# Differential attention layer: coefficient product of the second softmax on GpSimd and one 512-wide addition on VectorE, in place of four fused operations on VectorE

## What was changed

VectorE still makes the coefficients c2 (128x4). The product c2 * e2 for all four heads becomes one 512-wide operation on GpSimd, which comes in its order after the two additions of the rotation. VectorE waits for it and adds e1 in one 512-wide operation. The signal `q_sq`, which this layer did not use, goes from GpSimd to VectorE.

```diff
                         nc.vector.tensor_tensor(B.c2[:, 0:4], B.c1[:, 0:4], B.rs[:, 0:4], ALU.mult).then_inc(coef2.sem, 1)
-                        dve.wait_ge(*coef2(2 * (s - 2) + 1))
-                        for b in range(4):
-                            m = nc.vector.scalar_tensor_tensor(out=p4(1)[:, b * P:(b + 1) * P], in0=p4(1)[:, b * P:(b + 1) * P],
-                                                               scalar=B.c2[:, b:b + 1], in1=p4(0)[:, b * P:(b + 1) * P],
-                                                               op0=ALU.mult, op1=ALU.add)
-                        m.then_inc(u_ready.sem, 1)
+                        dve.wait_ge(*q_sq(s - 1))
+                        nc.vector.tensor_tensor(p4(1), p4(1), p4(0), ALU.add).then_inc(u_ready.sem, 1)
...
+                if on(2) and diff:
+                    h = (g - 2) % N
+                    p2 = B.p[:, h % 2, 1, :].rearrange("p (b k) -> p b k", b=4)
+                    pool.wait_ge(*coef2(2 * (s - 2) + 1))
+                    nc.gpsimd.tensor_tensor(p2, p2, B.c2[:, 0:4].unsqueeze(2).broadcast_to([P, 4, P]),
+                                            ALU.mult).then_inc(q_sq.sem, 1)
...
-        made.update({u_ready: G, relued: G, coef: G, coef2: 2 * G, k_rs: G, chip.folded: 1})
+        made.update({q_sq: G, u_ready: G, relued: G, coef: G, coef2: 2 * G, k_rs: G, chip.folded: 1})
```

## What the kernel has to compute

```python
def _L1_attn_ref(x, Wq, Wk, Wv, Wo, lam):      # 16 heads, 4 kv heads, head dim 128, two halves of 64
    ...                                        # q, k, v projected; q and k rotated (rope)
    q1, q2 = (q[..., :SUB], q[..., SUB:])
    k1, k2 = (k[..., :SUB], k[..., SUB:])
    scale = 1.0 / jnp.sqrt(jnp.float32(SUB))
    s1 = jnp.einsum('bhqd,bhkd->bhqk', q1, k1) * scale
    s2 = jnp.einsum('bhqd,bhkd->bhqk', q2, k2) * scale
    ...                                        # causal window of 64
    a1 = jax.nn.softmax(s1.astype(jnp.float32), axis=-1).astype(x.dtype)
    a2 = jax.nn.softmax(s2.astype(jnp.float32), axis=-1).astype(x.dtype)
    diff = jax.nn.relu(a1 - lam[None, :, None, None] * a2)
    diff = diff / (jnp.sum(diff, axis=-1, keepdims=True) + 1e-06)
    out = jnp.einsum('bhqk,bhkd->bhqd', diff, v)
    out = out.transpose(0, 2, 1, 3).reshape(B, S, N_HEADS * HEAD_DIM)
    return out @ Wo
...
    x = _layernorm(x + _L1_attn_ref(x, ...), axis=-1)
```

## Baseline

| what | value |
|---|---|
| time, three runs | 3180.74, 3181.8, 3621.71 us; median 3181.8 |
| the profiled execution | 3184.91 us, span 3183.1 us |
| operations of line 774 (the four of a step) | 256, from 2094.9 to 2632.0 us of the span |
| a step in 2200 to 2543 us | 41 steps in 343 us, 8.37 us each |
| busy in 2200 to 2370 us (170 us) | PE 153.28, DVE 142.91, ACT 125.46, POOL 39.31 us |
| granted TensorE clock there | 0.97 of full speed |

### One profiled run, no edit

The page is one execution under the profiler, slowest core; times in us unless marked ns, Lnnn a source line. Parts: engine busy times, 40 slices in busy tenths (PEclk is TensorE's granted clock), DMA queues, the critical chain, the costliest instruction groups (busy, mean ns, idle before and its releaser), DMA issues. The chain is left out here.

```text
span 3183.1 us, 57778 instructions
## 1 busy us (share of the span) xinstructions
PE 2644.1 (83%) x18978; PEld 2279.0 (72%) x18978; DVE 2078.1 (65%) x5263; ACT 1619.3 (51%) x5751; POOL 779.1 (24%) x867
## 2 busy tenths in 40 slices
PE   2221999999799999968999999778998888999967
PEld 1011899999577777746888877667877777999944
DVE  4875566666677777765555555578888874555544
ACT  3321677776555556542222222267777775555531
POOL 0614333333233333332111121012222210001010
PEclk8555999999899999988999999879999999999988
DMA  5012200000000000020000000000000001000000
GB/s 201 20 35 60 79 5 5 5 3 4 1 1 0 0 0 0 0 95 11 20 20 22 27 20 20 20 34 1 0 0 0 0 0 34 5 7 5 5 1 26
DMA packets 29466, 62.82 MB, mean 20 GB/s; under 512 B 4909, under 2 KB 22480, under 8 KB 27224
## 3 DMA queue, kind: packets, MB, share of 16 engines
q1 hardware_dynamic: 26328, 56.21, 5.0%
q0 software_dynamic: 3072, 5.78, 0.6%
HBM read 54.89 MB, written 9.70 MB: 20 GB/s over the span
## 5 line engine op out<-in xcount | busy, mean ns | idle before, releaser
L561 ACT ACTIVATE p<-bank,nm 128x128 f32<-128x128 f32 x1280 | 450.2, 384 | 34.9 <-DVE nm L713 34.3
L874 POOL TENSOR_TENSOR work<-work 128x512 f32<-128x512 f32 x128 | 162.8, 1272 | 746.7 <-DVE work L658 746.7
L1278 ACT ACTIVATE weights_a<-bank 128x512 f32<-128x512 f32 x128 | 76.5, 598 | 430.2 <-PE bank L1238 430.2
L146 PE MATMUL bank<-weights_b_r,qko_r 128*128 128x256 f32 x1792 | 289.8, 290 | 0.0
L561 ACT ACTIVATION_READ_ACCUMULATOR p<-bank,nm 128x1 f32 x1280 | 287.9, 225 | 0.0
L386 PE MATMUL bank<-ident,p 128*128 128x128 f32 x1280 | 202.7, 281 | 69.4 <-DVE p L761 29.4
L703 DVE TENSOR_REDUCE nmr<-bank 128x4 f32<-128x512 f32 x384 | 250.7, 680 | 9.8 <-PE bank L369 7.9
L471 PE MATMUL bank<-work,weights_a 128*128 128x128 f32 x2048 | 251.2, 276 | 1.2 <-ACT qko L592 0.7
L471 PEld LDWEIGHTS bank<-work,weights_a 128*128 128x128 f32 x2048 | 245.9, 193 | 7.6 <-ACT qko L592 0.9
L146 PEld LDWEIGHTS bank<-weights_b_r,qko_r 128*128 128x128 f32 x1792 | 243.5, 192 | 0.6 <-DVE qko_r L697 0.4
L1320 DVE TENSOR_TENSOR weights_a<-weights_a,bank 128x512 f32<-128x512 f32 x128 | 88.0, 688 | 233.7 <-ACT weights_a L1278 233.6
(11 more groups left out here) (356 smaller groups left out, 7012.5 us busy)
## 6 DMA issues: line engine op xcount, KB each, us to landing
weights_a<-l0f_experts_in SPq DMA_DIRECT2D x16, 768.0 KB, 4.1
weights_b<-l0a_wg_in SPq DMA_DIRECT2D x1, 2304.0 KB, 9.2
X<-x_in SPq DMA_DIRECT2D x1, 2048.0 KB, 16.5
weights_a<-l0x_wq_in SPq DMA_DIRECT2D x1, 2048.0 KB, 12.6
weights_a<-l0x_wo_in SPq DMA_DIRECT2D x2, 1024.0 KB, 19.3
work<-ctxT_in SPq DMA_DIRECT2D x32, 64.0 KB, 1.9
work<-ctx_in SPq DMA_DIRECT2D x32, 64.0 KB, 1.8
weights_b<-l0f_wq_in SPq DMA_DIRECT2D x1, 2048.0 KB, 9.4
```

Of the source, the lines that this page charges most:

```text
L146: mm = nc.tensor.matmul(out, x, y, start=(first and n == 0), stop=(last and n == len(ops) - 1), **kw)
L561: e = nc.scalar.activation(B.p[:, h % 2, a, b * P:(b + 1) * P], PSs[a][:, b * P:(b + 1) * P], ACT.Exp, bias=B.nm[:, j:j + 1], scale=sc, ac ...
L874: nc.gpsimd.tensor_tensor(B.qr[:, :], B.t1[:, :], B.t2[:, :], ALU.add).then_inc(q_roped.sem, 1)
```

## Expected

It took the chain from c2 to u to be paid in full in each of 64 steps: 1.94 us against 1.17, 0.8 more, 64 x 0.8 = 51 us over 3183, forecast as 3233 us, range 3214 to 3252.

## Measured

The kernel now needs 1.3% more time.

| | before | after |
|---|---|---|
| median time | 3183.4 us (3180.7 to 3190.2) | 3225.8 us (3222.0 to 3228.4, 4 runs) |
| span of the profiled execution | 3183.1 us | 3219.8 us |
| ratio of the times | | 1.0129, 95% interval 1.0117 to 1.0142 |
| VectorE busy over the span | 2078.1 us | 2046.9 us |
| GpSimd busy over the span | 779.1 us | 846.5 us |

The kernel became 42 us slower, 1.3%. The last two lines of the table are worked out from the timelines: from the end of the 128x4 operation that makes c2 (L771) to the end of the operation that makes u, and between the starts of L771 in successive steps.

What follows compares the result with a forecast made beforehand.

Steps and rivals of the forecast that it cites:

- the size and sign: Whole kernel: 3233 us, 1.6% slower; chances: faster by over 2% 0.01, within 2% 0.79, slower by over 2% 0.20.
- The chain is paid in full: Differential layer, 64 steps: neither ScalarE nor VectorE has slack, so whatever lies between c2 and u is paid in full.
- The step that was mis-sized: From c2 to u: product 1.05 us, two handovers of 0.1, addition 0.69; 1.94 against 1.17, 0.8 us more a step.
- The step that named too many engines: Differential layer: ScalarE (Relu, copies, exponentials) and VectorE (row maxima) both lack slack and go on only when u is made.
- The rival: Differential layer: TensorE, 90% busy, sets the pace and absorbs the longer chain; time stays at 3183 us; no separate chance.

## Looking back

### Why the prediction of the size and sign held, and which term was off

**Main cause.** The change made the kernel 42 us slower (3183.4 to 3225.8 us, ratio 1.0129, interval 1.0117 to 1.0142) because it lengthened a chain that every one of the 64 steps of the differential layer pays in full: from the coefficients c2 to u, the input of ScalarE's Relu. The chain went from 1.175 to 1.845 us, 0.67 us more; 64 x 0.67 is 43 us. Step by step, 55 of the 63 distances from one c2 to the next are longer by 0.65 to 0.69 us, seven by 0.41 to 0.60, and one is 0.24 shorter; the mean is 0.63 us, 39.8 us from the first c2 to the last.

**The chain is paid in full.** The prediction held that whatever lies between c2 and u is paid in full, and read this from ScalarE's wait for u (1.83 us in every step) and from VectorE waiting almost nowhere for TensorE's scores (0.7 us in 41 steps). Five kernels show it as a line (us; means of c2 to u and of a step):

```
                                         c2 to u   step     time
before                                   1.175     8.515    3183.4
product and addition both on VectorE     1.451     8.784    3202.5
product on GpSimd (the change)           1.845     9.147    3225.8
fused, unused GpSimd product beside it   1.991     9.295    3235.3
product twice on GpSimd                  2.961    10.286    3298.8
```

From the first line to the last the chain grows by 1.786 us and the step by 1.771, with no bend; in each kernel the step becomes longer by 94 to 99% of what c2 to u does. Which engine lengthens it does not matter. The way back to the next c2 goes through ScalarE's Relu, its copies and its exponentials: in 32 of the 64 steps of the kernel before, VectorE's first operation for c2 waits for the last of them, and in the other 32 it comes straight behind VectorE's own operations.

**Two parts of the 42 us.** With both operations on VectorE the kernel took 3202.5 us: 18 to 19 us come from the split of one fused pass, whose four operations overlap, into two dependent ones (1.45 against 1.18 us). The other 23 us come from GpSimd, whose 512-wide product takes 1.04 us where VectorE's takes 0.69, and from one handover more.

**The step that was mis-sized.** The prediction put the difference at 0.8 us a step, 51 us; it was 0.67, 43 us. The length of the product was estimated well (1.05 against 1.041 measured), but each handover between engines was taken as 0.1 us, 0.2 together; they measured 0.08 from VectorE to GpSimd and 0.04 back. That is 0.08 us, and rounding 0.77 up to 0.8 made most of the rest: 64 x 0.13 is 8 us, about the difference between the 51 us forecast and the 42 measured.

**The step that named too many engines.** The prediction held that ScalarE and VectorE both have no slack, VectorE because it hardly waited for the scores. But VectorE did wait in the kernel before, for ScalarE: for its squares of the layer norm (L601), its copy of x (L516) and its exponentials (L561); total us, times, longest:

```profile
DVE ve L803 <- ACT junk L601: 18.4, 10, 1.8
DVE xT_lo L680 <- ACT xT_hi L516: 16.6, 10, 1.7
...
DVE rs L766 <- ACT p L561: 9.5, 21, 0.5
```

That is 44.5 us from 2200 to 2543 us, 1.1 us a step. And of the two engines, it is ScalarE's wait that the time follows. With the addition left out (the result is then not the layer's), so that ScalarE took GpSimd's product directly and VectorE went on after c2 without waiting, VectorE was busy 1.1 us a step less than before the change, and the kernel took 3183.2 us, the time before (ratio 0.9988, 0.9976 to 1.0000). The chain to ScalarE was then 1.12 us in place of 1.175, and the step shorter by just that difference (0.06 us). VectorE's busy time, which the change cut by 31 us in all, was worth nothing by itself; the work that follows u comes back to VectorE through ScalarE's Relu and copies. Whether a delay of VectorE alone, with ScalarE served on time, would cost anything was not tried.

**The rival.** TensorE, busy 90% of this stage, could have set the pace and hidden the chain. It did not: the smallest lengthening, 0.28 us with both operations on VectorE, already made the step 0.27 us longer, and with a second GpSimd product on the path the kernel took 3298.8 us, 73 us over the changed one, as much as the added 1.12 us in 64 steps gives (71 us). The share of busy time said nothing here; that VectorE hardly waited for the scores (0.7 us in 41 steps) said it.

**Contention.** GpSimd and VectorE do hold each other up where both work on two inputs from on-chip memory (SBUF): with the fused operations kept and an unrelated GpSimd product started beside them, the kernel took 3235.3 us, 51 us over the one before, and one of the four fused operations read up to 1231 ns in place of 341. It is no part of the 42 us between c2 and u, since there VectorE stands idle while GpSimd works, and the chain adds up from the plain durations: 0.08 + 1.04 + 0.04 + 0.69 = 1.85 us. The Trainium skill has this as a rule, in the page "SBUF — State Buffer", section "Who interferes with whom": a VectorE instruction with two SBUF inputs contends with a GpSimd instruction that reads SBUF, and the pair of ports that the two engines share is an exclusive lock. The trace agrees for the fused operations: in 42 steps the second of the four reads 1.13 us beside GpSimd's 1.13, in the other 22 the first reads 1.23 beside GpSimd's 1.04, and the other three keep their 0.34 to 0.35 in nearly all of them. The same hold delays c2 itself, in every step but two, as told in the last section; it does so in the kernel before and in the changed one (from the start of the first of the three small operations to the end of c2 it is 0.98 and 0.96 us in the mean), so it is no part of the 42 us either.

### What to carry to other kernels

Where an engine waits for a value in every step, a change is priced by the time from the last input of that value to the value, summed over engines and handovers, and not by the busy time it takes from one of them. One fused pass over the data, in several operations that overlap, beats two dependent passes even on the same engine (1.18 against 1.45 us here). An idle GpSimd is no free help for VectorE: in this trace its product is 1.5 times as long (1.04 against 0.69 us), and run beside two-input operations of VectorE it holds them up, so that it cannot be hidden there.

### What the runs showed of the hardware

- GpSimd's 512-wide f32 product with a coefficient broadcast over 128 columns took 1041 ns, and its 512-wide addition of two full operands 1274 ns; VectorE took 692 ns for either form.
- An operation on GpSimd that nothing waits for lengthened four fused operations of VectorE from 1.14 to 1.93 us, in 22 of the 64 steps to 2.02. The record that starts first need not be the one that goes through: in those 22 steps the first fused operation starts 0.04 us before GpSimd's and is the one that is held.
- The same hold is in the kernel before, where it looks like slow small operations. In its timeline a 128x4 product of VectorE (L767) ends together with GpSimd's addition (2362.92 and 2362.90 us), while VectorE's rotation products of 0.22 us, with one input from the matmul banks, run beside it unhindered:

```profile
2361.63 1.27 POOL L874 TENSOR_TENSOR work<-work 128x512 f32<-128x512 f32 x1 [3.70 <-DVE work L658]
2361.66 0.22 DVE L665 TENSOR_TENSOR t2k<-bank,l1a_sin 128x64 f32<-128x64 f32 x1
2361.80 0.22 DVE L666 TENSOR_TENSOR t2k<-bank,l1a_sin 128x64 f32<-128x64 f32 x1
...
2362.01 0.91 DVE L767 TENSOR_TENSOR c<-sums,nlam 128x4 f32<-128x4 f32 x1
...
2362.86 0.46 POOL L882 TENSOR_TENSOR work<-t1k,t2k 128x128 f32<-128x128 f32 x1
...
2363.02 0.31 DVE L771 TENSOR_TENSOR c<-c,rs 128x4 f32<-128x4 f32 x1
```

This holds for 62 of the 64 steps: L767 ends some 0.02 us after GpSimd's 512-wide addition (L874), and L771, which makes c2, some 0.02 us after its 128-wide one (L882), whether they read long or short. In the two last steps of the layer, where GpSimd has no rotation to add, they take 0.13 and 0.16 us. The instances of L767 (duration min/median/max in ns) and the last step but one:

```profile
L767 DVE TENSOR_TENSOR c<-sums,nlam x64: 131/328/916, 2093.6 to 2630.8; 128x4 f32<-128x4 f32 x64
```
```profile
2622.65 0.17 DVE L766 RECIPROCAL rs<-sums 128x4 f32<-128x4 f32 x1
2622.74 0.13 DVE L767 TENSOR_TENSOR c<-sums,nlam 128x4 f32<-128x4 f32 x1
2622.97 0.16 DVE L771 TENSOR_TENSOR c<-c,rs 128x4 f32<-128x4 f32 x1
```

From the start of L766 c2 takes 0.48 us there, and 1.00 us in the mean of the 62 other steps. So GpSimd's additions put c2 off by some 0.5 us a step, an estimate from these two numbers. What this costs the kernel before was not tried.
